# Decoder layer on eight cores: order of the first decay product, pieces of the first eight weight transfers, one more split unit, re-laid tables

**Profile.** How to read it: one execution, slowest core, us unless ns; L and a number is a source line. 1 busy time by engine, 2 the same in 40 slices (tenths; PEclk the granted TensorE clock), 3 DMA queues, 4 the chain that set the end, 5 groups by cost and what they waited for, 6 DMA issues and landing times.

```text
span 269.5 us, 3498 instructions; the slowest of 8 cores (264.6 to 269.5 us)
## 1 busy us (share of the span) xinstructions
PE 258.0 (96%) x1231; PEld 199.6 (74%) x1231; DVE 214.5 (80%) x288; ACT 186.6 (69%) x324; POOL 8.7 (3%) x16
## 2 busy tenths in 40 slices
PE   7998699999999999999999999989999999999992
PEld 6553588888888888888888766757776787578982
DVE  1100689897997979999789798999899995799784
ACT  8711678887796986988867647399578496664920
POOL 0000000001510000000000000000000000000000
PEclk9999799999999999999999999999999999999999
DMA  6999999999999999999999979958385677383001
GB/s 161 267 269 328 326 328 342 333 338 344 336 336 343 345 333 340 327 341 336 336 342 340 328 254 332 359 210 300 120 272 201 233 286 255 111 308 120 2 0 39
DMA packets 12001, 72.93 MB, mean 271 GB/s; under 512 B 1728, under 2 KB 2240, under 8 KB 4048
## 3 DMA queue, kind: packets, MB, share of 16 engines
q1 hardware_dynamic: 11376, 72.29, 80.1%
q10 hardware_dynamic: 576, 0.35, 0.6%
q0 software_dynamic: 32, 0.07, 0.1%
HBM read 72.44 MB, written 0.26 MB: 270 GB/s over the span
## 4 chain that ended last, share of the span: by engine, by line
PE 75%; issue 11%; DMA 8%; DVE 3%; SPq 2%; ACT 1%; POOLq 0%; POOL 0%; DVEq 0%
PE proj L1056 40%; PE acc L1056 16%; DMA raw<-weights 8%; PE turned_ps L1149 7%; PE y_ps L1183 3%; PE y_ps L1279 3%; PE scores_ps L1264 2%; PE scores_ps L1171 2%; SPq L392 2%; DVE w_lo L676 1%; PE scores_ps L1113 1%; ACT w_hi L444 0%; PE proj L1113 0%; PE y_ps L1113 0%; DVE pb L933 0%
## 5 line engine op out<-in xcount | busy, mean ns | idle before, releaser
L676 DVE TENSOR_TENSOR w_lo<-raw,w_hi 128x1024 fp32r<-128x1024 f32 (+2 forms) x116 | 135.2, 1203 | 11.3 <-ACT w_hi L444 11.0
L444 ACT ACTIVATE w_hi<-raw 128x1024 fp32r<-128x1024 f32 (+2 forms) x116 | 114.9, 1039 | 5.9 <-DMA raw<-weights 5.6
L1056 PE MATMUL proj<-w_hi,x_hi 128*128 128x512 f32 (+1 forms) x164 | 69.9, 427 | 0.0
L1056 PE MATMUL proj<-w_lo,x_hi 128*128 128x512 f32 (+1 forms) x164 | 64.2, 391 | 0.0
L1056 PE MATMUL proj<-w_hi,x_lo 128*128 128x512 f32 (+1 forms) x164 | 50.7, 390 | 0.0
L1056 PEld LDWEIGHTS proj<-w_hi,x_hi 128*128 128x128 f32 x164 | 31.3, 191 | 6.5 <-issue 1.6
L1056 PEld LDWEIGHTS proj<-w_hi,x_lo 128*128 128x128 f32 x164 | 30.9, 189 | 6.8
L1056 PEld LDWEIGHTS proj<-w_lo,x_hi 128*128 128x128 f32 x164 | 31.3, 191 | 6.3 <-issue 1.4
L1056 PE MATMUL proj<-raw,x_raw 128*128 128x512 f32 x40 | 18.2, 597 | 0.1
L591 ACT ACTIVATE pb<-pb,neg_max 128x128 f32<-128x128 f32 x32 | 12.5, 391 | 5.4 <-DVE neg_max L926 5.4
L1056 PEld LDWEIGHTS proj<-raw,x_raw 128*128 128x128 f32 x40 | 7.2, 189 | 8.2 <-issue 6.5
(11 more groups left out here) (168 smaller groups left out, 370.6 us busy)
## 6 DMA issues: line engine op xcount, KB each, us to landing
raw<-weights SPq DMA_DIRECT2D x56, 1024.0 KB, 14.5
raw<-ffn_weights SPq DMA_DIRECT2D x6, 1024.0 KB, 5.8
raw<-weights SPq DMA_DIRECT2D x8, 512.0 KB, 16.4
raw<-ffn_weights SPq DMA_DIRECT2D x2, 704.0 KB, 4.8
raw<-ffn_weights SPq DMA_DIRECT2D x1, 768.0 KB, 4.2
x_raw<-x_t ACTq DMA_DIRECT2D x1, 256.0 KB, 8.1
ctx_raw<-ctx_t SPq DMA_DIRECT2D x1, 256.0 KB, 13.8
x_res<-x_rows SPq DMA_DIRECT2D x1, 256.0 KB, 15.3
```

Of the source, the lines that this page charges most:

```text
L444: nc.scalar.activation(dst, src, ACT.Copy).then_inc(hi_done, 1)
L676: nc.vector.tensor_tensor(slot_rows(w_lo, n, rows), src, slot_rows(w_hi, n, rows).bitcast(FP32), ALU.subtract).then_inc(lo_done, 1)
L1056: ins = nc.tensor.matmul(bank, left, right, start=(first and m == 0), stop=(last and m == len(high + low) - 1))
```

**Timings so far.**

- timed, median of 3: 269.53 us (269.3 to 270.13)
- profiled execution, its own time: 271.29 us
- its span, slowest core (core 3): 269.5 us
- spans of the other seven cores: 264.6 to 266.2 us
- mean granted clock, core 3 / others: 0.993 / 0.994 to 1.000
- granted clock of core 3 from 27 to 30, 30 to 33, 33 to 36, 36 to 42 us: 1.00, 0.53, 0.90, 1.00 (1.00 is 2.4 GHz)
- TensorE busy: 258.0 us (96%)
- VectorE busy: 214.5 us (80%)
- ScalarE busy: 186.6 us (69%)
- first weight product in core 3: 8.90 us
- read from memory: 72.44 MB, 270 GB/s over the span

**Computes.**

```python
# x: (8, 128, 512), context: (8, 128, 512); per core one element
def attn(x):     # 32 heads of 128; block scan of 32 = decayed causal attention
    q, k, v = split(silu(x @ qkv_w.T))
    y = (q @ k.T * decay[h]) @ v              # decay[h][i, j] = exp(-slope_h * (i - j)), i >= j
    y = norm_w * y * rsqrt(mean(y * y) + eps)
    return sigmoid(x @ gate_w.T) * y @ out_w.T
def xattn(x, c): # 32 query heads, 8 key/value heads, rotary positions, mask
    p = softmax(where(mask == 0, -1e9, rope(x @ Wq) @ rope(c @ Wk).T / sqrt(128)))
    return (p @ (c @ Wv)) @ Wo
def ffn(x):      # integer weights times scales, hidden size 1376
    return (silu(x @ w_gate.T * s_g) * (x @ w_up.T * s_u)) @ w_down.T * s_d
x = layernorm(x + attn(x)); x = layernorm(x + xattn(x, ctx)); x = layernorm(x + ffn(x))
```

**Modification.**

- VectorE makes the first decay product (probs 0) before any subtraction of a low half; before, one low half (half 8, of q1) stood ahead of it.
- The first two units come in four transfers of 256 KB each (rows of 2 KB). The other six of the first eight come in two transfers of 512 KB (rows of 4 KB). Before, unit 0 and units 5 to 7 were one transfer each (rows of 8 KB), units 1 to 4 two.
- Cross-attention output unit 6 is no longer whole but split.
- One warm-up matmul fewer, 10 instead of 11.
- The rest of both tables is re-laid by a few halves here and there.

```diff
--- before.py
+++ after.py
@@ -107,13 +107,13 @@
 
 
 
-WHOLE = {UNIT[name] for name in (("q", 0), ("k", 0), ("out", 7), ("outx", 0), ("outx", 1), ("outx", 6), ("outx", 7), ("qx", 0), ("kx", 1), ("v", 0), ("gate", 0))}
+WHOLE = {UNIT[name] for name in (("q", 0), ("k", 0), ("out", 7), ("outx", 0), ("outx", 1), ("outx", 7), ("qx", 0), ("kx", 1), ("v", 0), ("gate", 0))}
 SPLIT = [n for n in range(len(UNITS)) if n not in WHOLE]
 
 COPIED = [n for n in range(len(UNITS)) if n not in WHOLE or n >= FFN_START]
 
-PIECES = {n: [slice(0, 2), slice(2, 4)] for n in range(5)}
-PIECES[0] = [slice(0, KC)]
+PIECES = {0: [slice(k, k + 1) for k in range(KC)], 1: [slice(k, k + 1) for k in range(KC)],
+          2: [slice(0, 2), slice(2, 4)], **{n: [slice(0, 2), slice(2, 4)] for n in range(3, RING)}}
 
 
 COLUMN_HALVES = [slice(0, DIM // 2), slice(DIM // 2, DIM)]
@@ -136,31 +136,32 @@
-HI_AHEAD = {("gate", 0): 9, ("square", 0): 10, ("q", 1): 12, ("y_hi", 0): 14, ("turned_q", 1): 17, ("v", 1): 19,
...
-            ("turned_probs", 5): 116, ("exps", 6): 121, ("turned_probs", 6): 122, ("turned_probs", 7): 123,
-            ("load_silu", 0): 125, ("x_hi", 2): 127, ("f_gate", 0): 128, ("f_gate", 1): 131, ("mid_hi", 0): 134,
...
-LO_AHEAD = {("probs", 0): 9, ("z", 0): 10, ("norm_w", 0): 11, ("y", 0): 12, ("y_lo", 0): 14, ("k_t", 1): 16,
...
-            ("yx_lo", 4): 113, ("normalise", 6): 115, ("normalise", 7): 116, ("yx_lo", 6): 123,
-            ("side_outx", 0): 124, ("normed", 2): 129, ("mid", 0): 130, ("mid", 1): 132, ("mid_lo", 0): 134,
...
+HI_AHEAD = {("gate", 0): 9, ("square", 0): 10, ("q", 1): 12, ("y_hi", 0): 14, ("turned_q", 1): 17, ("v", 1): 20,
...
+            ("turned_qx", 5): 114, ("exps", 5): 117, ("turned_probs", 5): 118, ("exps", 6): 121,
+            ("turned_probs", 6): 122, ("turned_probs", 7): 123, ("yx_hi", 7): 124, ("load_silu", 0): 126,
...
+LO_AHEAD = {("z", 0): 10, ("norm_w", 0): 11, ("y", 0): 12, ("y_lo", 0): 14, ("k_t", 1): 16, ("probs", 1): 18,
...
+            ("row_max", 6): 114, ("normalise", 6): 116, ("normalise", 7): 117, ("yx_lo", 7): 123,
+            ("normed", 2): 126, ("mid", 0): 130, ("mid", 1): 132, ("mid_lo", 0): 133, ("mid", 2): 135,
...
...
@@ -1190,7 +1191,7 @@
 
 
             pe.wait_ge(zeros_set, 1)
-            keep_clock(11, squares, width=DIM // 2)
+            keep_clock(10, squares, width=DIM // 2)
 
 
             pe.wait_ge(x_in, 16)
```

More of the change, by code:

```diff
@@ L136 @@
 OUT_SPLITS = splits_before("out", GROUPS)
-HI_AHEAD = {("gate", 0): 9, ("square", 0): 10, ("q", 1): 12, ("y_hi", 0): 14, ("turned_q", 1): 17, ("v", 1): 19,
[L140 to L147, removed]
-            ("turned_probs", 5): 116, ("exps", 6): 121, ("turned_probs", 6): 122, ("turned_probs", 7): 123,
-            ("load_silu", 0): 125, ("x_hi", 2): 127, ("f_gate", 0): 128, ("f_gate", 1): 131, ("mid_hi", 0): 134,
-            ("f_gate", 2): 137, ("mid_hi", 1): 138}
@@ L152 @@
-LO_AHEAD = {("probs", 0): 9, ("z", 0): 10, ("norm_w", 0): 11, ("y", 0): 12, ("y_lo", 0): 14, ("k_t", 1): 16,
[L153 to L160, removed]
-            ("yx_lo", 4): 113, ("normalise", 6): 115, ("normalise", 7): 116, ("yx_lo", 6): 123,
-            ("side_outx", 0): 124, ("normed", 2): 129, ("mid", 0): 130, ("mid", 1): 132, ("mid_lo", 0): 134,
-            ("mid", 2): 135, ("mid_lo", 2): 137, ("sum", 3): 138}
@@ new lines @@
+HI_AHEAD = {("gate", 0): 9, ("square", 0): 10, ("q", 1): 12, ("y_hi", 0): 14, ("turned_q", 1): 17, ("v", 1): 20,
+            ("square", 1): 21, ("q", 2): 23, ("y_hi", 1): 25, ("k", 2): 26, ("turned_q", 2): 27, ("gate", 2): 29,
+            ("square", 2): 31, ("q", 3): 33, ("y_hi", 2): 35, ("k", 3): 36, ("turned_q", 3): 37, ("v", 3): 39,
+            ("gate", 3): 40, ("square", 3): 42, ("q", 4): 43, ("y_hi", 3): 46, ("v", 4): 49, ("square", 4): 53,
+            ("q", 5): 54, ("y_hi", 4): 55, ("k", 5): 56, ("turned_q", 5): 60, ("v", 5): 61, ("square", 5): 62,
+            ("q", 6): 65, ("y_hi", 5): 66, ("turned_q", 6): 67, ("v", 6): 69, ("square", 6): 72, ("y_hi", 6): 74,
+            ("turned_q", 7): 76, ("gate", 7): 78, ("square", 7): 80, ("load_exp", 0): 86, ("y_hi", 7): 89,
+            ("vx", 0): 90, ("x_full", 1): 91, ("turned_qx", 0): 96, ("turned_qx", 0): 96, ("exps", 0): 97,
+            ("turned_probs", 0): 101, ("exps", 1): 102, ("turned_probs", 1): 106, ("exps", 2): 107,
+            ("turned_kx", 1): 108, ("turned_probs", 3): 110, ("exps", 4): 113, ("turned_qx", 5): 114,
+            ("turned_qx", 5): 114, ("exps", 5): 117, ("turned_probs", 5): 118, ("exps", 6): 121,
+            ("turned_probs", 6): 122, ("turned_probs", 7): 123, ("yx_hi", 7): 124, ("load_silu", 0): 126,
+            ("f_gate", 0): 128, ("f_gate", 1): 135, ("mid_hi", 0): 136, ("mid_hi", 1): 138}
@@ new lines @@
+LO_AHEAD = {("z", 0): 10, ("norm_w", 0): 11, ("y", 0): 12, ("y_lo", 0): 14, ("k_t", 1): 16, ("probs", 1): 18,
+            ("z", 1): 21, ("y", 1): 22, ("y_lo", 1): 25, ("k_t", 2): 26, ("rows", 0): 28, ("z", 2): 30,
+            ("y", 2): 32, ("y_lo", 2): 34, ("k_t", 3): 36, ("probs", 3): 38, ("z", 3): 41, ("y", 3): 44,
+            ("y_lo", 3): 45, ("k_t", 4): 46, ("probs", 4): 49, ("z", 4): 52, ("y", 4): 54, ("y_lo", 4): 55,
+            ("k_t", 5): 58, ("probs", 5): 60, ("z", 5): 61, ("y", 5): 63, ("y_lo", 5): 66, ("k_t", 6): 68,
+            ("cap", 1): 71, ("y", 6): 72, ("y_lo", 6): 76, ("ctx_lo", 0): 78, ("z", 7): 80, ("y", 7): 83,
+            ("y_lo", 7): 84, ("rotated_kx", 0): 85, ("residual", 0): 86, ("rope_scale", 0): 90, ("qx", 0): 91,
+            ("qx", 1): 92, ("capped", 0): 95, ("normalise", 0): 97, ("normalise", 1): 101, ("normalise", 2): 105,
+            ("normalise", 3): 107, ("normalise", 4): 109, ("yx_lo", 3): 110, ("normalise", 5): 113,
+            ("row_max", 6): 114, ("normalise", 6): 116, ("normalise", 7): 117, ("yx_lo", 7): 123,
+            ("normed", 2): 126, ("mid", 0): 130, ("mid", 1): 132, ("mid_lo", 0): 133, ("mid", 2): 135,
+            ("mid_lo", 2): 137, ("sum", 3): 138}
```

**Outcome.** New time over old: 1.0041, so close to no change.

| | before | after |
|---|---|---|
| timed, median of 21 | 269.36 us | 270.68 us |
| ratio after / before | | 1.0041, 95% interval 1.0024 to 1.0057 |
| span of the profiled execution, slowest core | 269.5 us (core 3) | 268.5 us (core 2) |
| spans of the others | 264.6 to 266.2 us | 264.4 to 268.3 us |
| mean span of the eight cores | 265.8 us | 266.6 us |

The kernel is slower: the ratio is 1.0041, and the medians are 1.3 us apart. The profiled execution of before had one late core, which hides this; the mean over the cores goes the way of the timed result.

The account below looks back on a forecast made before the run. Bound by weight arrival until about 31 us, then by TensorE. Slowest core 1.9 + 0.9 + 0.7 = 3.5 us, others 1.7 + 0.7 = 2.4; 2.6 taken off 269.5 gives 266.9 us, range 265.0 to 269.0.

Parts of the forecast that it names:

- The seam: With the first decay product ahead of q1's low half, q1 starts earlier: 1.9 us (slowest core), 1.70 (core 0).
- From about 31 us on the kernel is bound by TensorE.: From about 31 us TensorE runs one 12-matmul unit after the other; before that, the arrival of weights bounds the kernel.
- The pieces: Smaller rows of the weight transfers may move q1's landing by a microsecond either way; counted as nothing.
- its way to the other side: 2 KB rows of the first two units land q1 3 us later on slowest core: 270.5 us; slower 0.07.
- Output unit 6: Cross-attention output 6, split instead of whole: 2.76 us instead of 3.43, 0.7 us less on TensorE.
- The first product: At the start, finer pieces and the shorter warm-up bring it forward by up to 0.5 us; counted as nothing.
- The clock: Slowest core, y_ps and q1 after idle time: with less idle, perhaps half of 1.9 us returns, 0.9 us.

**Why the prediction missed.**

The main cause of the slower time is the new cut of the weight transfers, and most of it the cut of units 5 to 7 (k, v and gate of group 1) from one transfer with 8 KB rows into two with 4 KB rows. Put back alone, it takes 2.1 us off the span of the slower of two neighbouring cores (268.19 to 266.05 us, means over the pairs at full clock, which is the measure of the kernels' spans in this section; the two were measured on different chips, and the same step taken on one chip, with the old cut of the first two units, gives 1.9 us); with the old cut of all eight units 2.6 us go (to 265.58 us), and the rest of the change is then 1.4 us faster than the kernel before (267.00 us). The new cut alone in the kernel before costs 1.45 us, on one chip. The changed kernel's median is 270.68 us against 269.36; the prediction was 266.9, faster.

Point by point:

- **The seam.** The prediction held that with the decay product ahead of the low half of q1 TensorE's wait of 1.7 to 3.8 us goes and q1 begins up to 1.9 us earlier. This happened: the wait is gone in all eight cores and q1 begins 1.6 us earlier on the mean. The step that failed is the next one, that this time stays won. With this edit alone in the kernel before, the slower core of a pair was 0.15 us faster with an error of 0.25. The term of 1.7 to 1.9 us was worth that, nothing clear of the error.
- **"From about 31 us on the kernel is bound by TensorE."** This is the premise under it. It holds for the kernel before, where TensorE waits for no low half from 20 to 150 us; what fails is that it still holds when q1 begins earlier, since the weights land hardly ahead of TensorE. With the decay product first alone, k1, v1 and gate1 landed at 27.8, 31.0 and 34.5 us, no earlier than the 28.0, 31.0 and 34.6 of the kernel before (means of eight cores), and in two of the four cores that were at full clock in its profile TensorE waited 1.7 and 2.4 us in all for low halves. In the other two it waited 0.6 us, for another reason: ScalarE's table puts the copy of the second half of q1 behind the gate activation, in one of them 2 us after that half had landed (23.9 and 25.94 us). Two lines of the chain of waits in core 3 before give the period of a group:

```profile
49.24 2.74 PE proj L1056 x12
...
66.12 2.74 PE proj L1056 x12
```

  TensorE uses five 1.05 MB units in 16.9 us (49.24 to 66.12 us), which is 311 GB/s; a core moved 320 to 327 GB/s from 27 to 39 us in the kernel before. The two are 3% to 5% apart, so by this estimate the ring of eight slots refills hardly faster than it is emptied, and in this stretch TensorE can run only a little earlier before it meets the landing of the weights. The kernel before showed it, not as a wait of TensorE but one engine ahead of it. Timeline of ScalarE in its core 1:

```profile
38.55 1.06 ACT L444 ACTIVATE w_hi<-raw 128x1024 fp32r<-128x1024 f32 x1 [1.14 <-DMA raw<-weights]
...
41.45 1.06 ACT L444 ACTIVATE w_hi<-raw 128x1024 fp32r<-128x1024 f32 x1 [0.41 <-DMA raw<-weights]
...
44.86 1.06 ACT L444 ACTIVATE w_hi<-raw 128x1024 fp32r<-128x1024 f32 x1 [0.43 <-DMA raw<-weights]
...
47.90 1.06 ACT L444 ACTIVATE w_hi<-raw 128x1024 fp32r<-128x1024 f32 x1 [0.46 <-DMA raw<-weights]
...
50.98 2.01 ACT L444 ACTIVATE w_hi<-raw 128x1024 fp32r<-128x1024 f32 x2 [0.58 <-DMA raw<-weights]
```

  These copies already started at the moment their weights landed; the wait for the decay product only hid that. The Trainium skill (HBM Reference, Specifications) says that the two cores of a pair share some 716 GB/s, about 358 each; here cores 0 and 1 together moved 705 GB/s from 21 to 33 us before the change, which agrees for that mean. It is no fixed ceiling for a shorter stretch: from 24 to 27 us the same two cores moved 407 and 423, together 830 GB/s.
- **The pieces.** The prediction counted nothing for them and named a delay of q1 by 3 us as its way to the other side. It looked at the wrong unit: q1, in two pieces both before and after, landed about as before (25.1 us against 25.4, means of eight cores); k1, v1 and gate1 landed later, at 29.3, 33.6 and 37.1 us instead of 28.0, 31.0 and 34.6. That its 270.5 us lies near the measured 270.68 is luck. A pair of cores moved 7.2 to 7.5 MB from 21 to 33 us instead of 8.4 to 8.5 MB, with its DMA engines about as busy, and TensorE waited 0.6 to 3.5 us in all for low halves, the wait ahead of q1 included, where it had had no such wait before the change. With units 5 to 7 whole again they landed at 27.8, 31.3 and 34.7 us. The term set to zero measures 1.9 to 2.1 us for units 5 to 7 and 0.5 to 0.7 us for the first two, of which the 0.5 is not clear of its error of 0.3.
- **Output unit 6.** Split, it was to save 0.7 us; between the context keys and the last output columns the traces give 84.4 us before and 83.9 after in all cores, so about 0.5 us. Right in kind, a little smaller; the tables changed in this stage too, and no run split the unit alone.
- **The first product** was to come up to 0.5 us earlier and came 0.3 us earlier, on the mean.
- **The clock.** The forecast returned 0.9 us of clock loss to the slowest core, half of 1.9. The times that it went by give 3.94 - 2.76 = 1.2 us for q1 and 1.58 - 1.16 = 0.4 us for y_ps, 1.6 in all and not 1.9. That loss was one late core's in the profiled execution (its q1 took 3.94 us); in the seven others the first product of q1 took 0.47 to 0.48 us, not the 0.77 of that core, so the kernel's usual time held little of it, as the prediction had allowed for when it took 2.6 us off and not 3.5.
- **Tables.** With the old cut the whole rest of the change was worth 1.4 us, of which the decay product alone gives 0.15 and the last stage with the split unit 0.5. The remaining 0.7 us lie in the re-laid tables, in the shorter warm-up, or in these acting together with the decay product; no run separated them, and the error of such a difference is 0.4 us.

What stays open is why units 5 to 7 in two transfers of 4 KB rows land later. That they lose their share to longer rows beside them explains little of it: with the next eight units cut the same way they landed at 29.0, 33.1 and 36.0 us, and the slower core of a pair took another 2.5 us. That short rows are slow as such isn't shown either, as the last section tells. The cut changes three things at once: the length of a row, the number of transfers, and how memory is read, since a whole unit lies in one stretch of 1 MB and each of its two pieces takes every other 4 KB of it. No run separated them.

**What to carry to other kernels.**

When a wait at one seam is removed, first ask what ends next there: look one engine up the chain (here the copies that wait for DMA) for waits that are small but already there at unit after unit, and compare the bytes that the compute stage eats in a microsecond with what the DMA delivers. Here they lay within 3% to 5% of each other, and an earlier start was worth nothing that could be measured, as the transfers came no earlier. And look for work that the old wait hid on other engines: here a copy that stood behind the gate activation. Cutting transfers finer was a cost of its own in this start: try it only on those whose first piece somebody waits for, and measure it alone.

**What the runs showed of the hardware that was not expected.**

- The rows of a transfer mattered at sizes where I had expected no difference: with units 5 to 7 in 4 KB instead of 8 KB rows, a pair of cores moved 7.3 to 7.6 MB instead of 8.4 to 8.6 MB in 12 us (the first two units in 8 and 4 KB rows in both). The Trainium skill (DMA: Bandwidth & Descriptors, Specifications) puts the smallest transfer that still runs at line rate at 512 B; both sizes are far above it, and here the measurement decides. The typical packet agrees with the page: in the packet records from 9 to 60 us the median packet of 4 KB took 159 ns and the median one of 8 KB 309 ns, nearly the same rate. What differs is the tail. Of stretches of 3 us in which a core moved almost only 4 KB packets the slowest had 158 GB/s in the changed kernel and 167 in the kernel before, where the slowest with 8 KB packets had 292 in both.
- It isn't a plain rule of size. From 9 to 21 us, with units 0 and 1 in 2 KB rows, a pair moved 7.2 to 7.6 MB; with unit 0 in 8 KB and unit 1 in 4 KB rows 6.5 to 6.7 MB. Finer rows were faster there, in part by catching up (in the first 9 us a pair had moved 2.9 to 3.1 MB with them and 3.3 to 3.4 without), and cost 0.5 to 0.7 us at the end all the same.
- Two neighbouring cores share unevenly, and the cut of the first transfers changes by how much: 114 to 133 GB/s against 200 to 206 in the first 9 us after the change, 172 to 176 against 190 to 195 before. The four cores with the lower rate then had the four longest spans (267.2 to 268.5 us against 264.4 to 265.9); before, too, the four cores with the lower rate had the longest, 265.5 to 269.5 us against 264.6 to 265.1.
- After an idle time of 3.8 us on TensorE the granted clock of one core was 0.53 from 30 to 33 us; in cores with up to 2.1 us of idle time there y_ps took 1.16 us instead of 1.58, and the first products of q1 0.48 us instead of 0.77.
